# A selective-scan kernel: Softplus's logarithm in a PSUM bank, one product moved from VectorE to GpSimd, and the state copied by VectorE

## What was changed

Three things are done. The logarithm of runs 2 to 17 is written by ScalarE into the PSUM bank pair of the C rows instead of SBUF (runs 0 and 1 of each image use another bank pair and SBUF); `log1p` and `dlt` read it there, and `cumsum`, whose second input was `dlt` itself, reads it as that input. For this the chain moves to states 2, 3 and 4 of a run, and TensorE spreads the first C row of a run only after `cumsum`. GpSimd makes 10 of a run's 16 products with C instead of 9, VectorE 6 instead of 7, with other state numbers. The copy of the last state column goes from GpSimd to VectorE, behind `times_b` of the next piece.

```diff
@@ -52,13 +52,14 @@
 RING = 12
 BLOCK = 4
 CRING = 6
-BY_POOL = (1, 3, 4, 6, 8, 10, 11, 13, 15)
-BY_DVE = (0, 2, 5, 7, 9, 12, 14)
+BY_POOL = (0, 1, 2, 3, 4, 7, 10, 11, 13, 15)
+BY_DVE = (5, 6, 8, 9, 12, 14)
 Y_BANK, V_BANK, C_BANK = 0, (2, 4), 6
 
 LAG, LEAD, Y_AT = 3, 3, 3
 DT_AT, DT_USED = 9, 12
-CUBIC_AT, LOG1P_AT, DLT_AT, CUMSUM_AT, UX_AT = 5, 5, 6, 7, 13
+FIRST_CUBIC_AT, FIRST_LOG1P_AT, FIRST_DLT_AT, FIRST_CUMSUM_AT = 5, 5, 6, 7
+CUBIC_AT, LOG1P_AT, DLT_AT, CUMSUM_AT, UX_AT = 2, 2, 3, 4, 13
 LN_1E12 = 27.631021115928547
 CUB_SCALE = 3 ** -0.5
 LOG_MARGIN = 6e-8
@@ -155,6 +156,18 @@
         def two_banks(bank):
 
             return PS[:, bank:bank + 2, :].rearrange("p a n -> p (a n)")[:, 0:PC]
+
+        def log_at(r):
+
+            return two_banks(Y_BANK) if r == 0 else u(TL, PC) if r == 1 else two_banks(C_BANK)
+
+        def in_c_bank(r):
+
+            return 2 <= r < RUNS
+
+        def slot(r, first, later):
+
+            return first if r == 0 else later
 
         def piece_at(r):
 
@@ -455,7 +468,7 @@
                     pool.wait_ge(g_ready.sem, g_ready.at(b, t + 1))
                     nc.gpsimd.tensor_tensor(ring(G, t), ring(G, t), u(UX[r % 2], PC), ALU.mult)\
                         .then_inc(gu_ready.sem, 1)
-                    if r + 1 < RUNS and n == CUBIC_AT:
+                    if r + 1 < RUNS and n == slot(r, FIRST_CUBIC_AT, CUBIC_AT):
                         cubic(r + 1)
                     if r + 1 < RUNS and n == UX_AT:
                         dlt_x(r + 1)
@@ -463,10 +476,6 @@
                 def after_scan(t):
 
                     r, n = divmod(t, NSTATE)
-                    if carries(t):
-                        alone(pool, (scanned, scanned.at(b, t + 1)))
-                        last = G[t % RING] + (0 if r // 3 % 2 else PC - 1)
-                        nc.gpsimd.tensor_copy(CARRY[:, n:n + 1], U[:, last:last + 1]).then_inc(carried.sem, 1)
                     if n in BY_POOL:
 
                         turn, k = divmod(by_pool(t), CRING)
@@ -612,7 +621,9 @@
 
                 def softplus_ln(r):
                     act.wait_ge(sp_exp.sem, sp_exp.at(b, r + 1))
-                    f(u(TL, PC), u(CS[r % 2], PC), ACT.Ln, bias=small(ONE, 128)).then_inc(sp_ln.sem, 1)
+                    if in_c_bank(r):
+                        act.wait_ge(*product(b, (r - 2) * NSTATE + BY_DVE[-1]))
+                    f(log_at(r), u(CS[r % 2], PC), ACT.Ln, bias=small(ONE, 128)).then_inc(sp_ln.sem, 1)
 
 
 
@@ -904,7 +915,7 @@
                 broadcast(0, 0, 0, V_BANK[0], b_full)
                 broadcast(0, 1, 0, V_BANK[1], b_full)
                 pe.wait_ge(dt_sb.sem, dt_sb.at(b, 2))
-                broadcast(0, 0, 1, C_BANK, c_full)
+                broadcast(0, BY_DVE[0], 1, C_BANK, c_full)
 
                 def add_y(t):
 
@@ -931,6 +942,10 @@
                         broadcast(*divmod(t + 2, NSTATE), 0, V_BANK[t % 2], b_full)
                     if t >= LAG:
                         add_y(t - LAG)
+                    if n == CUMSUM_AT and in_c_bank(r + 1):
+
+                        pe.wait_ge(cs_ready.sem, cs_ready.at(b, r + 2))
+                        broadcast(r, BY_DVE[0], 1, C_BANK, c_full)
                     if n in BY_DVE:
 
                         pe.wait_ge(*product(b, t))
@@ -938,7 +953,7 @@
                         r1, k1 = divmod(after, len(BY_DVE))
                         if dt_here and n == DT_AT:
                             dt_product(r + 2)
-                        elif r1 < RUNS:
+                        elif r1 < RUNS and not (k1 == 0 and in_c_bank(r1 + 1)):
                             broadcast(r1, BY_DVE[k1], 1, C_BANK, c_full)
                 for t in range(PIECES - LAG, PIECES):
                     add_y(t)
@@ -1130,22 +1145,22 @@
                 def log1p(r):
                     dve.wait_ge(sp_cubic.sem, sp_cubic.at(b, r + 1))
                     dve.wait_ge(sp_ln.sem, sp_ln.at(b, r + 1))
-                    v.scalar_tensor_tensor(out=u(TL, PC), in0=u(TL, PC), scalar=LOG_MARGIN, in1=u(TW, PC),
+                    v.scalar_tensor_tensor(out=log_at(r), in0=log_at(r), scalar=LOG_MARGIN, in1=u(TW, PC),
                                            op0=ALU.add, op1=ALU.min).then_inc(sp_log1p.sem, 1)
 
                 def dlt(r):
                     dve.wait_ge(sp_log1p.sem, sp_log1p.at(b, r + 1))
-                    v.scalar_tensor_tensor(out=u(DL[r % 2], PC), in0=u(DL[r % 2], PC), scalar=0.0, in1=u(TL, PC),
+                    v.scalar_tensor_tensor(out=u(DL[r % 2], PC), in0=u(DL[r % 2], PC), scalar=0.0, in1=log_at(r),
                                            op0=ALU.max, op1=ALU.add).then_inc(dlt_ready.sem, 1)
 
                 def cumsum(r):
                     q, i = divmod(r, 3)
                     dve.wait_ge(dlt_ready.sem, dlt_ready.at(b, r + 1))
-                    d, o = u(DL[r % 2], PC), u(CS[r % 2], PC)
+                    d, least, o = u(DL[r % 2], PC), log_at(r), u(CS[r % 2], PC)
                     if q % 2:
-                        d, o = d[:, ::-1], o[:, ::-1]
+                        d, least, o = d[:, ::-1], least[:, ::-1], o[:, ::-1]
                     last = CS[(r + 1) % 2] + (0 if q % 2 else PC - 1)
-                    v.tensor_tensor_scan(o, d, d, U[:, last:last + 1] if i else 0.0, ALU.add, ALU.max)\
+                    v.tensor_tensor_scan(o, d, least, U[:, last:last + 1] if i else 0.0, ALU.add, ALU.max)\
                         .then_inc(cs_ready.sem, 1)
 
                 def y_run(r):
@@ -1187,6 +1202,11 @@
                             .then_inc(scanned.sem, 1)
                         if t + 1 < PIECES:
                             times_b(t + 1)
+                        if carries(t):
+
+                            dve.wait_ge(scanned.sem, scanned.at(b, t + 1))
+                            last = G[t % RING] + (0 if q % 2 else PC - 1)
+                            v.tensor_copy(CARRY[:, n:n + 1], U[:, last:last + 1]).then_inc(carried.sem, 1)
                         if n == Y_AT and r >= 1:
                             y_run(r - 1)
                         if n in BY_DVE:
@@ -1194,11 +1214,11 @@
                             dve.wait_ge(scanned.sem, scanned.at(b, t + 1))
                             dve.wait_ge(c_full.sem, c_full.at(b, by_dve(t) + 1))
                             v.tensor_tensor(ak, gk, two_banks(C_BANK), ALU.mult).then_inc(ch_dve.sem, 1)
-                        if r + 1 < RUNS and n == LOG1P_AT:
+                        if r + 1 < RUNS and n == slot(r, FIRST_LOG1P_AT, LOG1P_AT):
                             log1p(r + 1)
-                        if r + 1 < RUNS and n == DLT_AT:
+                        if r + 1 < RUNS and n == slot(r, FIRST_DLT_AT, DLT_AT):
                             dlt(r + 1)
-                        if r + 1 < RUNS and n == CUMSUM_AT:
+                        if r + 1 < RUNS and n == slot(r, FIRST_CUMSUM_AT, CUMSUM_AT):
                             cumsum(r + 1)
                 y_run(RUNS - 1)
 
```

## The computation

```python
dlt = softplus(dt_proj(x_proj(xs)) + dt_bias)
dA  = dlt[..., None] * A_log
phi = exp(-cumsum(dA, axis=L))
dbx = dlt[..., None] * b[:, :, None] * xs[..., None]
h   = phi * cumsum(dbx / (phi + 1e-12), axis=L)
y   = einsum('bkdln,bknl->bkdl', h, c) + Ds * xs   # n = 16 states, L = 2304
```

## Baseline

| what | value |
| --- | --- |
| time, median of 3 runs | 5746.82 us (5742.38 to 5749.06) |
| the profiled execution: time, span | 5751.57 us, 5749.8 us |
| VectorE busy | 4640.6 us (81%) |
| GpSimd busy | 3865.7 us (67%) |
| TensorE matmul busy | 3981.1 us (69%) |
| ScalarE busy | 3475.2 us (60%) |
| mean granted TensorE clock | 0.891 of full speed |
| within the scan, 2300 to 2400 us: VectorE, GpSimd, ScalarE, TensorE busy | 98.58, 89.09, 72.06, 66.26 us |

### Profiler output for the unedited kernel

How to read it: one execution, slowest core, us unless ns; L and a number is a source line. 1 busy time by engine, 2 the same in 40 slices (tenths; PEclk the granted TensorE clock), 3 DMA queues, 4 the chain that set the end, 5 groups by cost and what they waited for, 6 DMA issues and landing times.

```text
span 5749.8 us, 53173 instructions
## 1 busy us (share of the span) xinstructions
PE 3981.1 (69%) x12984; PEld 1903.9 (33%) x12984; DVE 4640.6 (81%) x3901; ACT 3475.2 (60%) x3784; POOL 3865.7 (67%) x2948
## 2 busy tenths in 40 slices
PE   6766666668676666666867666666677766666667
PEld 4422222234442222222444222222244322222223
DVE  4499999994449999998444999999844499999984
ACT  3477777752447777775244777777524477777742
POOL 2189898980218989897021998998702199899870
PEclk8888898899888988989988898998998889899898
DMA  0121122210012212221001121222100112122110
GB/s 23 30 66 64 64 65 65 65 48 8 7 35 61 66 61 68 63 65 47 8 7 35 63 64 64 66 65 63 46 9 7 38 64 66 64 63 66 62 43 6
DMA packets 108690, 279.16 MB, mean 49 GB/s; under 512 B 21892, under 2 KB 21892, under 8 KB 107236
## 3 DMA queue, kind: packets, MB, share of 16 engines
q1 hardware_dynamic: 107908, 271.91, 15.5%
q10 hardware_dynamic: 448, 3.54, 0.2%
HBM read 262.39 MB, written 5.90 MB: 47 GB/s over the span
## 4 chain that ended last, share of the span: by engine, by line
DVE 33%; issue 31%; PE 26%; POOL 4%; ACT 4%; DVEq 1%; DMA 0%; POOLq 0%; ACTq 0%; SPq 0%
PE psum L746 14%; DVE work L1186 13%; DVE psum L1172 8%; PE psum L916 5%; DVE work L1133 3%; DVE work L1148 2%; POOL work L456 2%; PE psum L825 2%; DVE work L1196 1%; PE psum L794 1%; PE psum L898 1%; POOL work L475 1%; DVE work L1070 1%; DVE small L1060 1%; PE psum L881 1%
## 5 line engine op out<-in xcount | busy, mean ns | idle before, releaser
L456 POOL TENSOR_TENSOR work<-work 128x768 f32<-128x768 f32 x1152 | 2148.0, 1870 | 54.4 <-ACT work L665 54.4
L916 PE MATMUL psum<-work,packed_weights 128*128 128x512 f32 (+1 forms) x4608 | 1937.8, 549 | 94.1 <-DVE work L1157 46.9
L898 PE MATMUL psum<-b_c_split_rows,state_selectors 96*128 96x512 bf16 x3312 | 900.5, 357 | 1311.8 <-DVE work L1186 1238.3
L656 ACT ACTIVATE work<-work,neg_a 128x768 f32<-128x768 f32 x1152 | 1026.3, 929 | 1013.9 <-PE psum L916 1010.4
L1186 DVE TENSOR_TENSOR_SCAN work<-work,small,psum 128x768 f32<-128x768 f32 x768 | 1387.9, 1807 | 41.8
L475 POOL TENSOR_TENSOR work<-work,c_rows_spread 128x768 f32<-128x768 f32 x648 | 1175.5, 1814 | 120.3 <-DVE work L1186 117.3
L916 PEld LDWEIGHTS psum<-work,packed_weights 128*128 128x128 f32 x4608 | 888.4, 214 | 934.9 <-issue 822.2
L1172 DVE TENSOR_TENSOR psum<-work,psum 128x768 f32<-128x768 f32 x1152 | 1082.7, 940 | 43.4 <-PE psum L898 25.7
L665 ACT ACTIVATE work<-work,small,neg_a 128x768 f32<-128x768 f32 x1152 | 1077.0, 1015 | 7.4 <-DVE work L1148 2.3
L898 PEld LDWEIGHTS psum<-b_c_split_rows,state_selectors 96*128 96x128 bf16 x3312 | 227.1, 102 | 1929.7 <-DVE work L1186 1666.6
L1186 DVE TENSOR_TENSOR_SCAN work<-work,psum 128x768 f32<-128x768 f32 x384 | 670.9, 1747 | 9.1 <-ACT work L656 3.3
(11 more groups left out here) (138 smaller groups left out, 3821.6 us busy)
## 6 DMA issues: line engine op xcount, KB each, us to landing
c_rows_spread<-c_rows SPq DMA_DIRECT2D x1296, 192.0 KB, 3.3
b_c_split_rows<-work SPq DMA_DIRECT2D x48, 144.0 KB, 3.6
scan_input<-in_x SPq DMA_DIRECT2D x4, 864.0 KB, 6.5
out<-work ACTq DMA_DIRECT2D x4, 864.0 KB, 4.9
c_rows<-dt_and_c_rows SPq DMA_DIRECT2D x4, 576.0 KB, 5.0
work<-in_xpw SPq DMA_DIRECT2D x4, 258.0 KB, 2.7
packed_weights<-in_pack SPq DMA_DIRECT2D x1, 979.5 KB
b_c_split_rows<-in_masks SPq DMA_DIRECT2D x4, 236.2 KB
```

The costliest lines, as they stand in the source:

```text
L456: nc.gpsimd.tensor_tensor(ring(G, t), ring(G, t), u(UX[r % 2], PC), ALU.mult)\
L656: f(ring(A, t), u(DL[r % 2], PC), ACT.Exp, scale=NA[:, k:k + 1]).then_inc(a_ready.sem, 1)
L898: last = mm(PS[:, bank + c0 // 512, 0:cw], spread, PBC[:, 2 * which + s, at + c0:at + c0 + cw], start=True, stop=True)
L916: last = mm(PS[:, Y_BANK + c0 // 512, 0:cw], ident, ring(A, t)[:, c0:c0 + cw], start=(n == 0), stop=(n == NSTATE - 1), skip_group_check=True)
```

## On the chip

Change in run time: +0.48%.

The changed kernel takes 5772.96 us (median of 5 runs, 5772.09 to 5779.1), the kernel before 5746.85 us beside it: a ratio of 1.0048, 95% interval 1.0034 to 1.0063. The change is a small loss. The forecast was 5594 us.

What follows compares the result with a forecast made beforehand. The prediction took VectorE to bound the scan, as long as GpSimd keeps up. Its terms, 175 + 68 - 80 - 10 = 153 us saved, gave 5594 us, range 5545 to 5720.

Steps and rivals of the forecast that it cites:

- The bound: In the scan VectorE is busy 98.58 of 100 us, so work spared there shortens the time nearly one for one.
- The logarithm in PSUM: `log1p`, `dlt` and `cumsum` on VectorE drop to their least times, 2.74 us less per run, 175 us in 64 runs.
- One product fewer per run on VectorE: VectorE makes one product less in each of 72 runs, at 0.943 us each: 68 us saved.
- The copies on VectorE: 768 one-column copies at 0.152 us add at most 117 us to VectorE; partly hidden, so counted as 80 us.
- a way to 700 us if each waited for GpSimd: VectorE's 768 copies wait for GpSimd, costing about 700 us, time near 6200 us; held unlikely, slower overall 0.18.
- 10 us for C rows that now come later and for GpSimd's bunched products: Allowance of 10 us lost to later C rows and to GpSimd's products bunched at the start of a run.

## Afterwards

### Why the prediction was wrong

The forecast was 5594 us, 153 us faster; the kernel became 26 us slower. The main cause is one wait that the forecast did not look for: the change has VectorE take up `log1p` at state 2 of a run instead of state 5, while ScalarE writes the logarithm behind eight Sigmoids, as before, and VectorE stands 255.7 us idle until it comes. With nothing changed but the logarithm moved ahead of those Sigmoids, the kernel took 5517.65 us, 255.3 us less.

- **The bound** (VectorE sets the pace of the scan) was right for the large terms: 255.7 us of VectorE's idle time taken away gave 255.3 us, and 186.2 us more in the three instructions cost 192.7 us. It was not right for the copies: VectorE's busy time fell by 42.4 us without them, and the time by 15.4 us.
- **The logarithm in PSUM** was counted at 175 us, from the shortest against the median instructions. Its mechanism was right and its size near: with the logarithm put back into SBUF, its order on ScalarE being the early one in both, the kernel was 192.7 us slower (5710.39 against 5517.65). The medians counted too little: `log1p` took 2.61 us on average before, against a median of 2.14, and by the means the three instructions became 6.61 - 3.70 = 2.91 us shorter, 186 us in 64 runs. Part of the 192.7 us can be GpSimd's, whose busy time rose by 185.0 us with the logarithm in SBUF.
- **One product fewer per run on VectorE** was counted at 68 us; VectorE's products took 475.2 us before and 408.7 us after, 66.5 us less. No experiment changed the split alone, so what it gave the kernel's time is not shown.
- **The copies on VectorE** were counted at 80 us, with a way to 700 us if each waited for GpSimd. They cost 15.4 us net: with the logarithm early on ScalarE and the copy given back to GpSimd the kernel took 5502.23 us, against 5517.65 with the copy on VectorE. In the changed kernel no copy lasted longer than 0.160 us, beside a GpSimd that was busy 86.59 of the 100 us from 2300 to 2400.
- **The step that failed** is the allowance of "10 us for C rows that now come later and for GpSimd's bunched products". It priced what waits behind the new place of the chain `log1p`, `dlt`, `cumsum`, and put at nothing, without a reason, what the chain itself waits for: 255.7 us, measured. Of the two inputs of `log1p`, the change moves GpSimd's cubic along, and ScalarE's logarithm not.

The wait could have been read from the kernel before. Rows of its timeline in one run of the scan, which is 16 states (ScalarE's Sigmoids and logarithm, VectorE's products at states 0 and 2, its scan at state 3, and `log1p`):

```profile
2004.35 7.46 ACT L665 ACTIVATE work<-work,small,neg_a 128x768 f32<-128x768 f32 x8
2004.54 0.94 DVE L1196 TENSOR_TENSOR work<-work,psum 128x768 f32<-128x768 f32 x1
...
2010.77 0.94 DVE L1196 TENSOR_TENSOR work<-work,psum 128x768 f32<-128x768 f32 x1
2011.63 1.81 DVE L1186 TENSOR_TENSOR_SCAN work<-work,small,psum 128x768 f32<-128x768 f32 x1
2011.83 1.28 ACT L615 ACT_TABLE_LOAD   x1
...
2013.12 0.94 ACT L615 ACTIVATE work<-work,small 128x768 f32<-128x768 f32 x1
...
2021.29 1.08 DVE L1133 SCALAR_TENSOR_TENSOR work<-work 128x768 f32<-128x768 f32 x1
```

The logarithm ends at 2014.06 and `log1p` takes it at 2021.29: 7.2 us of slack. At state 2 `log1p` would stand where the scan of state 3 starts, at 2011.63, which is 2.4 us before the logarithm's end. With the new places alone in the kernel before, the measured wait was 159.2 us in 64 runs, 2.5 us each. The change also takes the products of states 0 and 2 from VectorE, 0.86 us each, so VectorE is there 1.7 us earlier still: 2.4 + 1.7 = 4.1 us, and 255.7 us in 64 runs are 4.0. Thus a part of the change that spares VectorE work lengthened the wait. This last step is arithmetic on rows and no experiment tests it; that the wait itself comes from the order on ScalarE is shown by the experiments.

Taken one from the next, the measured times part the loss: the bank gave 192.7 us; the split, the copies, the new places and the earlier logarithm together gave 5744.14 - 5710.39 = 33.8 us (5744.14 is the kernel before, measured beside the experiments); the wait took 255.3 us. These add up to the loss by construction, so that they do is no check. They do show that the forecast would have been off without the wait as well: 5517.65 us lies below the lower end of its range, 5545, and the gain is 226.5 us instead of 153. Most of that difference comes from the copies, counted at 80 us and measured at 15.4.

On the bank, the Trainium skill (SBUF — State Buffer, "Who interferes with whom") says that a VectorE instruction with two SBUF inputs contends with a GpSimd instruction that reads SBUF, and that one with at most one SBUF input outside the two-port modes does not. The traces agree: `log1p`, `dlt` and `cumsum` took 1.80, 2.23 and 2.54 us on average with two SBUF inputs (the logarithm put back into SBUF) and 0.96, 0.95 and 1.79 us with one input in PSUM.

### What to carry to other kernels

Before moving an instruction earlier in an engine's program, read for each of its inputs when the producer ends, subtract that from where the instruction would stand, and move the producer too if the result is negative; work taken off the engine on the way there shortens the slack further. When an engine that sets the pace gets less busy and the time does not fall, look in its groups for idle time that was 0.0 before: here one row held the whole loss. Giving VectorE one input from PSUM was worth 192.7 us here, beside a busy GpSimd; its price was the place: to share the bank the chain moved three states forward, to where ScalarE had not yet delivered its input. Times that are to be multiplied by a count should be means: here the median counted the gain low.

### What was not expected of the hardware

- A copy of one column (128 x 1, fp32) from SBUF to SBUF on VectorE never waited for GpSimd: 768 copies between 0.143 and 0.160 us in the changed kernel. The Trainium skill (SBUF — State Buffer, "Who interferes with whom") says that copies can enter modes in which they contend with GpSimd, when their operands meet the conditions; none of these copies was held up.
- Such a copy reads 0.15 us in the trace and delays VectorE by less. In the rows compared it added 0.06 us before a product (0.91 us from the start of the instruction ahead of it to the product, against 0.85 with the copy on GpSimd), and nothing before a scan (0.98 us both times).
- A scan with two SBUF inputs waits for GpSimd as an elementwise instruction does: with the logarithm put back into SBUF `cumsum` took 2.54 us on average in place of 1.79.
- The wait goes both ways: GpSimd's product with C took 2.00 us on average then, against 1.83 us with the logarithm in PSUM, and one that started inside a `cumsum` took 3.26 us.
